# Dynamic convolution and wavelet mixing: the low part of the weights over stacked row pairs

## What was changed

The low weights no longer run over the same operand as the high ones. A second stacked operand `xp` holds, for each pair of rows, x's high part of one row over that of the next, and `wpair` holds the low weights so that one matmul takes both rows: 15 matmuls of 128 or 256 columns in a bank in place of 30 of 64 to 192. The product of the low weights with x's low part is gone. `xp` is filled by four more DMAs for each chunk, in rows of 114 float16. The experts' kernels are no longer all resident: three of them are loaded again for every image, onto the space of `Z` and `rt`, behind the second unit's mixing. VectorE takes one expert a step where it took two operations, and writes the low weights in two halves. The channel sums leave TensorE: VectorE reduces each bank, GpSimd accumulates, and a few narrow matmuls make the group sums. The bias rows go into 16 spare partitions of `x1`, so the separate bias matmul of each output step is gone.

```diff
+    rest[0:H] = S5 * S5 * np.eye(H)
     for part in range(4):
-        for cc in range(EG):
-            for q in range(4):
-                r = 16 * part + 4 * cc + q
-                uc[r] = S5 * 2 * s * u[q]
-                v[r, cc] = split(S5 * t[q])[part % 2]
-    c["b2u"], c["b2v"] = uc, v.reshape(64, EG * W)
+        for q in range(4):
+            for cc in range(EG):
+                uc[16 * part + 4 * cc + q] = S5 * 2 * s * u[q]
+            rest[H + 4 * part + q] = split(S5 * t[q])[part % 2]
+    c["b2u"], c["irest"] = uc, rest
...
         acc = squares[:, 2 * ROWS * C:3 * ROWS * C]
-        Z = sb("Z", [128, 2, 2, JG, ZW], fp16)
-        rt = sb("rt", [128, 2 * JG, NB, HALF], fp32)
+        ZN, RN = 2 * JG * ZW, 2 * JG * NB * HALF
+        zr = sb("zr", [128, ZN + RN], fp32)
+        Z = zr[:, 0:ZN].bitcast(fp16).rearrange("p (s d j n) -> p s d j n", s=2, d=2, j=JG)
+        rt = zr[:, ZN:ZN + RN].rearrange("p (j b i) -> p j b i", j=2 * JG, b=NB)
...
         O = sb("O", [H, 2, EG, W], fp32)
         wc = sb("wc", [128, TAPS], fp32)
-        w16 = sb("w16", [128, 2, TAPS], fp16)
+        cw_last = sb("cw_last", [128, TAPS], fp32)
+        w16 = sb("w16", [128, TAPS], fp16)
+        wpair = sb("wpair", [128, 3, 4, C], fp16)
...
-        junk = sb("junk", [128, C // 2], fp32)
+        bank_sum = sb("bank_sum", [W, 2, C], fp32)
+        acc_sum = sb("acc_sum", [W, C], fp32)
+        csum = sb("csum", [C, 2], fp32)
...
@@ -267,9 +276,21 @@
                         r0 = 1 + f * HALF + q * CH
                         sp.dma_start(xs[64 * part:64 * part + 64, r0:r0 + CH, :],
                                      xring[64 * f:64 * f + 64, q % 2, part, :, :]).then_inc(xs_in[q % 2], 16)
+                for odd in range(2):
+                    for f in range(2):
+                        m0 = (f * HALF + q * CH) // 2 + 1 - odd
+                        sp.dma_start(xp[64 * odd:64 * odd + 64, m0:m0 + CH // 2, :],
+                                     xring[64 * f:64 * f + 64, q % 2, 0, 1 - odd:CH:2, :]).then_inc(xs_in[q % 2], 16)
+
+            def load_experts():
+                sp.dma_start(cw, A["cw"][:, 0:(NEXP - 1) * TAPS]).then_inc(cw_in, 16)
 
             def store_and_split(n, u, p, after, nn):
 
+                if p == 1:
+                    sp.wait_ge(S["m1_done"], (u + 1) * NG)
+                    sp.wait_ge(S["r_lo"], (u + 1) * NG)
+                    load_experts()
                 for e in range(NE):
                     sp.wait_ge(S["o_ready"], u * NE + e + 1)
                     sp.dma_start(outv[bass.ds(n, 1), :, e * EG + p * PC:(e + 1) * EG + p * PC, :].rearrange("a h c w -> (a h) c w"),
...
@@ -295,16 +316,25 @@
                 sp.dma_start(k[name][:], A[name]).then_inc(S["stats_in"], 16)
             for name in late_loads:
                 sp.dma_start(k[name][:], A[name]).then_inc(S["consts_in"], 16)
+            sp.dma_start(cw_last[:], A["cw"][:, (NEXP - 1) * TAPS:NEXP * TAPS]).then_inc(cw_in, 16)
+            sp.wait_ge(S["setup_chain"], N_SETUP)
+            load_experts()
             sp.wait_ge(S["pads"], 1)
             for q in range(NCH):
                 stack_chunk(0, q)
+            sp.wait_ge(S["bias_lo"], 1)
+            rows = x1w[:, 0:C * H].rearrange("p (g c h) -> p g c h", c=EG, h=H)
+            for part in range(4):
+                for c in range(EG):
+                    sp.dma_start(rows[H + 4 * part:H + 4 * part + 4, :, c, :],
+                                 bias_parts[16 * part + 4 * c:16 * part + 4 * c + 4, :, :]).then_inc(S["bias_rows"], 16)
             with sp.Fori(0, B) as b:
                 nxt = (b + 1) % B
                 measure_loads(nxt, b + 1)
...
-                       start=first and part == 0, stop=last and part == 1, skip_group_check=True)
-                return i
-
             def conv_bank(kk, slot):
 
-                n, last = 0, 6 * (ROWS + 2) - 1
                 for row in range(ROWS + 2):
                     lo, hi = max(row - 2, 0), min(row, ROWS - 1)
                     for dx in range(3):
                         w0 = (dx * 3 + lo - (row - 2)) * C
-                        for part in range(2):
-                            i = mm(PS[:, 6 + slot, lo * C:(hi + 1) * C], xsw[:, bass.ds((kk * ROWS + row) * WP + dx, LW)],
-                                   w16[:, part, w0:w0 + (hi - lo + 1) * C], start=(n == 0), stop=(n == last),
-                                   skip_group_check=True)
-                            n += 1
+                        mm(PS[:, 6 + slot, lo * C:(hi + 1) * C], xsw[:, bass.ds((kk * ROWS + row) * WP + dx, LW)],
+                           w16[:, w0:w0 + (hi - lo + 1) * C], start=(row == 0 and dx == 0), stop=False, skip_group_check=True)
+                for m in range(ROWS // 2 + 1):
+                    lo, hi = max(2 * m - 2, 0), min(2 * m + 1, ROWS - 1)
+                    t0 = lo - (2 * m - 2)
+                    for dx in range(3):
+                        i = mm(PS[:, 6 + slot, lo * C:(hi + 1) * C], xpw[:, bass.ds((kk * (ROWS // 2) + m) * WP + dx, LW)],
+                               wpair[:, dx, t0:t0 + hi - lo + 1, :], start=False, stop=(m == ROWS // 2 and dx == 2),
+                               skip_group_check=True)
                 i.then_inc(S["conv_done"], 1)
 
             def column_step(u, p, s, bank, depth):
...
@@ -464,12 +490,12 @@
                 if e >= 2:
                     pe.wait_ge(S["o_ready"], u * NE + e - 1)
                 bank = F_BANKS[e % 2]
-                mm(PS[0:H, bank, 0:EG * W], b2U[:, p * NE + e, :], k["b2v"][:], start=True, stop=False,
-                   skip_group_check=True)
                 for c in range(EG):
-                    for dpart in range(2):
-                        mm(PS[:, bank, 112 * c:112 * c + 112], x1_channel(dpart, p * PC + e * EG + c),
-                           k["icol"][:, 336:448], start=False, stop=False, skip_group_check=True)
+                    ch = p * PC + e * EG + c
+                    mm(PS[:, bank, 112 * c:112 * c + 112], x1w[:, bass.ds(ch * H, LW)], k["irest"][:], start=(c == 0), stop=False,
+                       skip_group_check=True)
+                    mm(PS[:, bank, 112 * c:112 * c + 112], x1_channel(1, ch), k["irest"][0:W, :], start=False, stop=False,
+                       skip_group_check=True)
 
             def cols_bands(u, e):
...
@@ -581,7 +607,7 @@
             attention_hidden(0)
             attention_logits(0)
             pe.wait_ge(S["setup_chain"], N_SETUP)
-            pe.wait_ge(S["bias_lo"], 1)
+            pe.wait_ge(S["bias_rows"], 16 * 4 * EG)
             pe.wait_ge(S["consts_in"], 16 * len(late_loads))
             pe.wait_ge(S["pads"], 2)
             first_bank(0)
...
@@ -591,32 +617,37 @@
                 conv_bank(1, 1)
                 for kk in (2, 3):
                     chunk_in(b, kk + 1)
-                    if kk == 2:
-                        pe.wait_ge(S["x1_lo"], b * NCONV + 1)
+                    pe.wait_ge(S["x1_sum"], b * NCONV + kk - 1)
                     conv_bank(kk, kk % 2)
-                    pe.wait_ge(S["x1_lo"], b * NCONV + kk)
-                    channel_sums(kk - 2, first=(kk == 2))
 
                 def conv(kk, o, t):
+                    pe.wait_ge(S["x1_sum"], b * NCONV + kk - 1)
                     conv_bank(kk, o)
-                    pe.wait_ge(S["x1_lo"], b * NCONV + kk)
-                    channel_sums(kk - 2)
                 chunk_in(b, NCH - 2)
                 chunk_in(b, NCH - 1)
                 pe.nop(nofuse=True)
                 straight(4, NCONV, conv)
-                channel_sums(NCONV - 2)
                 pe.wait_ge(S["m0_diag"], b + 1)
                 mm(PS[:, 5, 0:C], ones32[0:C, :], m0d[:], start=True, stop=True)
                 pe.wait_ge(S["x1_lo"], (b + 1) * NCONV)
-                channel_sums(NCONV - 1, last=True).then_inc(S["sums_done"], 1)
+                pe.wait_ge(S["x1_sum"], (b + 1) * NCONV - 1)
                 for s in range(4):
                     column_step(u0, 0, s, S1_BANKS[s], 0)
+                column_step(u0, 0, 4, S1_BANKS[0], 4)
                 pe.wait_ge(S["acc_done"], (b + 1) * NCONV)
+                mm(PS[0:C, 1, 0:1], acc_sum[:], ones32[:, 0:1], start=True, stop=True, skip_group_check=True)
                 for r in range(ROWS):
-                    i = mm(PS[:, 1, 0:C], ones32[:], acc[:, r * C:(r + 1) * C], start=(r == 0), stop=(r == ROWS - 1))
-                i.then_inc(S["sumsq_done"], 1)
-                for s in range(4, NS1):
+                    i = mm(PS[0:C, 1, 1:2], acc[:, r * C:(r + 1) * C], ones32[:, 0:1], start=(r == 0), stop=(r == ROWS - 1),
+                           skip_group_check=True)
+                i.then_inc(S["sums_done"], 1)
+                for s in range(5, 8):
+                    column_step(u0, 0, s, S1_BANKS[s % 4], 4)
+                pe.wait_ge(S["g_chain"], b * G_LINKS + G_SUMS)
+                for p in range(UNITS):
...
@@ -848,40 +879,43 @@
 
```

(122 more changed lines are left out.)

10 lines of the change are left out of this document (2 added, 8 removed).

## The program it belongs to

```python
# x: (16, 64, 112, 112) float32
x = x + conv_part(gn(x))     # gn: 32 groups of 2 channels, mean and variance over group and image
x = x + wavelet_part(gn(x))

def conv_part(x):            # dynamic convolution, K = 4 experts, 3x3, 64 -> 64 channels
    pooled = mean(x, (2, 3))
    aw = softmax(relu(pooled @ att_w1.T) @ att_w2.T, axis=1)
    out = conv(x, conv_w.reshape(4 * 64, 64, 3, 3), padding=1)
    return einsum('bkohw,bk->bohw', out.reshape(B, 4, 64, H, W), aw)

def wavelet_part(x):         # one level of a dual-tree wavelet, both ways
    yl, yh = dtcwt_fwd(x)    # filters of 13 and 19 taps over columns, then rows; 6 complex bands
    # complex two-layer block mixing of the channels of yh (4 blocks of 16), relu between
    return dtcwt_inv(yl, yh2)
```

## The kernel as it stood

| | before |
|---|---|
| median of 3 runs | 4071.04 us (4069.76 to 4076.81) |
| profiled execution, its own time | 4074.83 us |
| its span | 4073.0 us |
| granted TensorE clock, mean | 0.996 |
| PE matmul busy | 3786.0 us (93%) |
| PE weight load busy | 3284.2 us (81%) |
| VectorE busy | 2530.2 us (62%) |
| ScalarE busy | 2056.0 us (50%) |
| GpSimd busy | 1506.0 us (37%) |
| DMA | 197314 packets, 225.24 MB, mean 55 GB/s |

### One profiled run, no edit

One profiled execution on the slowest core, in us unless ns is written; L12 is line 12 of the kernel. 1 busy time (PEld: TensorE's weight loads), 2 busy tenths in 40 slices (PEclk: granted clock), 3 DMA queues, 4 the chain that ended last, 5 costly groups with the idle time before them and its releaser, 6 DMA issues.

```text
span 4073.0 us, 152984 instructions
## 1 busy us (share of the span) xinstructions
PE 3786.0 (93%) x63236; PEld 3284.2 (81%) x63236; DVE 2530.2 (62%) x4308; ACT 2056.0 (50%) x3740; POOL 1506.0 (37%) x1193
## 2 busy tenths in 40 slices
PE   5999999999999999999999999999999999999999
PEld 5788797887878779787887878878788787887877
DVE  4765747657476564766747567475674756747476
ACT  2554636546265463645636456363553635536355
POOL 3433424344243442434325344252432424334243
PEclk9999999999999999999999999999999999999999
DMA  4121221212212122120222202222031220312212
GB/s 121 26 72 45 55 73 32 72 34 55 73 36 73 29 55 77 50 59 25 57 75 54 59 20 66 66 54 64 18 76 53 55 64 23 75 49 55 68 29 71
DMA packets 197314, 225.24 MB, mean 55 GB/s; under 512 B 135184, under 2 KB 166816, under 8 KB 196512
## 3 DMA queue, kind: packets, MB, share of 16 engines
q1 hardware_dynamic: 196640, 215.51, 20.6%
HBM read 108.49 MB, written 51.38 MB: 39 GB/s over the span
## 4 chain that ended last, share of the span: by engine, by line
issue 45%; POOL 26%; PE 24%; DVE 2%; POOLq 1%; ACT 1%; SPq 0%; DMA 0%; DVEq 0%
POOL R L1153 11%; POOL Y L1145 6%; PE PS L458 6%; PE PS L481 4%; POOL TL L1172 4%; PE PS L348 3%; POOL RP L1163 3%; PE PS L444 2%; PE PS L471 2%; PE PS L453 2%; PE PS L467 1%; ACT rt L676 1%; DVE R L785 1%; PE PS L422 1%; PE PS L366 1%
## 5 line engine op out<-in xcount | busy, mean ns | idle before, releaser
L348 PEld LDWEIGHTS PS<-w,xs 128*128 128x128 f16 x13500 | 934.1, 98 | 75.3 <-issue 24.2
L348 PE MATMUL PS<-w,xs 128*128 128x192 f16 (+2 forms) x13500 | 944.6, 231 | 29.3 <-issue 13.0
L1153 POOL TENSOR_TENSOR R<-rt,R 128x672 f16<-128x672 f32 x416 | 607.3, 1460 | 695.1 <-DVE R L949 695.1
L785 DVE TENSOR_TENSOR Y<-PS,Y 128x256 f32 (+3 forms) x896 | 457.2, 552 | 205.5 <-ACT Y L684 204.3
L676 ACT ACTIVATE rt<-PS,b1s 128x448 f32<-128x448 f32 (+1 forms) x896 | 435.9, 539 | 204.5 <-POOL R L1153 171.8
L651 ACT CAST x<-PS 112x512 f32 (+1 forms) x224 | 131.1, 585 | 805.2 <-PE PS L348 805.2
L785 DVE TENSOR_TENSOR x<-PS,x 112x512 f32 (+1 forms) x224 | 154.7, 691 | 604.2 <-ACT Y L657 557.6
L1157 POOL TENSOR_TENSOR xring<-xc,xring 128x896 f16<-128x896 f32 x112 | 204.8, 1828 | 847.9 <-ACT xring L707 847.9
L1145 POOL TENSOR_TENSOR Y<-Y 112x512 f32<-112x512 f32 x208 | 263.8, 1268 | 637.7 <-ACT Y L657 637.7
L401 PE MATMUL PS<-Z,m1w 64*128 64x336 f16 x5376 | 466.3, 305 | 19.6 <-ACT rt L676 17.8
L942 DVE SCALAR_TENSOR_TENSOR Z<-PS,scol,Z 128x672 f16<-128x672 f32 x448 | 407.6, 913 | 102.5 <-ACT Z L668 98.6
(11 more groups left out here) (125 smaller groups left out, 7140.6 us busy)
## 6 DMA issues: line engine op xcount, KB each, us to landing
xc<-in_x SPq DMA_DIRECT2D x448, 224.0 KB, 3.5
xs<-xring SPq DMA_DIRECT2D x476, 114.0 KB, 2.5
out<-O SPq DMA_DIRECT2D x256, 196.0 KB, 2.5
Y<-in_x SPq DMA_DIRECT2D x14, 224.0 KB, 5.5
k_cw<-in_cw SPq DMA_DIRECT2D x1, 1152.0 KB, 5.2
xc<-in_m1raw SPq DMA_DIRECT2D x1, 256.0 KB, 2.6
rt<-in_m2raw SPq DMA_DIRECT2D x1, 128.0 KB, 2.5
k_m1s<-in_m1s SPq DMA_DIRECT2D x1, 128.0 KB, 2.6
```

The lines of the kernel that those rows point to most:

```text
L348: i = mm(PS[:, 6 + slot, lo * C:(hi + 1) * C], xsw[:, bass.ds((kk * ROWS + row) * WP + dx, LW)], w16[:, part, w0:w0 + (hi - lo + 1) * C], ...
L785: return v.tensor_tensor(o, a, b_, op)
L1153: v.tensor_tensor(bands(slot, 1), rt[:, :, :, :], bands(slot, 0), ALU.subtract).then_inc(S["r_lo"], 1)
```

## A guess before measuring

The prediction took TensorE to bound the convolution, with every column taken from it won. From 4071 us it took 320 us of gains and added 50 us coming back: about 3800 us, range 3725 to 3890 us.

## On the chip

The edit saved 4.7% of the run time.

The kernel took 3882.95 us (median; 3877.38 to 3891.51) against 4073.8 us before: a ratio of 0.9534, with a 95% interval of 0.9522 to 0.9547. It is 191 us faster. The forecast was 3800 us, with a range of 3725 to 3890 us.

The account below looks back on a forecast made before the run.

Parts of the forecast that it names:

- what comes back: Losses set against the gains, 50 us: bank hand-over 10 us, late stores or chunks 30 us, longer start 10 us.
- TensorE sets the pace, and its columns are the gain: Convolution: TensorE always busy, 0.42 ns a column; a bank falls from 10,240 to 7,680 columns, 242 us in 224 banks.
- The sum of the gains: Whole kernel: 242 us from banks, 48 us from bias matmuls and 30 us from column filters, about 320 us.
- The banks: Convolution banks: each goes from about 4.33 us to about 3.2 us, 1.08 us less, 242 us in 224 banks.
- The bias matmuls: Output steps: 448 columns, 256 times, at 0.42 ns are saved, 48 us; their profiled 393 ns contain overlap with neighbours.
- The column filters: Column filters, VectorE the busy engine: two 691 ns reductions and picks leave, about 2 us an image, 30 us saved.
- late stores or chunks may cost 2 us an image, 30 us: Inverse stages: short, many row transfers and the experts' reload, where DMA share touches 0.88, may cost 30 us.
- The bank hand-over: Convolution: copy, square, low part and reduction, 2.57 us, just fit the other bank's 3.2 us; 10 us allowed.
- The start: Start of the kernel: it becomes longer and may cost 10 us.
- The rival that did not come: Both inverse stages: short packets saturate DMA engines, 32 stages lose about 350 us, about 4100 us; chance of slower 0.04.

## Afterwards

### Why the prediction was right in its mechanism and short in what comes back

**TensorE sets the pace, and its columns are the gain: right.** The forecast was that in the convolution TensorE is busy all the time and that every column taken from it is won at 0.42 ns, 242 us in 224 banks. With the low weights undone alone, at 1,536 columns more in each bank, the kernel took 3938.2 us, where the same kernel with merged low weights and no pair transfers took 3806.5 us: 132 us against the 143 us that the columns make. The rest of the change (channel sums and bias matmuls off TensorE, the experts' reload) made 4072 into 3938 us, 134 us. The main cause of the faster kernel is that TensorE does less: its busy time fell by 330 us, from 3786.0 to 3455.7 us.

**The sum of the gains: two terms were wrong and cancel, which is luck.** The forecast's gains add up to 320 us: 242 from the banks, 48 from the bias matmuls and 30 from the column filters. The banks came near their price: without the pair transfers, 13 banks took 45.8 us in place of 59.4 us, 1.05 us less for each, against 1.08 us forecast. The bias matmuls were priced at 0.42 ns a column, 0.19 us each, 48 us in all, on the argument that their 393 ns in the profile contained overlap with their neighbours. In the trace one holds TensorE for 0.33 us, 83 us for 256, and the first unit's inverse stage, which lost eight of them, went from 36.0 to 33.2 us. Why a column of theirs costs more is open. The column filters were to become 2 us an image shorter, 30 us, since VectorE does fewer reductions there. In one image VectorE's work there did fall, from 11.8 to 10.6 us, but the stage became 0.65 us longer, 12.67 to 13.32 us, about 10 us in all: TensorE now waits 1.1 us an image (17.9 us) at their start for the low part of the last bank. Before, two channel sums stood in front of that point, and TensorE waited 0.2 us there in one image of the trace; that they covered the wait is an argument from this. The wait is 17.9 us without the pair transfers too, so it isn't theirs; it was not tried alone.

**What comes back: the mis-sized term.** The forecast allowed 50 us, and 141 us came back as idle time of TensorE. In it, "late stores or chunks may cost 2 us an image, 30 us" was the line that failed most, in size and in kind. Leaving out the pair transfers took 76 us off the kernel (3882.95 to 3806.5 us). The forecast feared the DMA engines' share, which touched 0.88 before; but with a quarter of the packets in each pair transfer and the same number of transfers the time fell by only 11 us, to 3872.2 us. What counts is the queue that issues them, one after another: four pair transfers take 2.6 to 3.8 us of it for each chunk, behind 2.4 us and more for the stacked rows, and the next chunk's load stood behind both. VectorE then waited 124 us in all for chunks in its normalising step, and the low part of `I`, which TensorE needs, stood behind that step in VectorE's order (44.6 us of TensorE's waits). With the chunk load issued ahead of the stacking, and every byte kept, the wait for chunks was gone and the kernel took 3826.5 us. So 56 of the 76 us are the place of one load in one queue.

Not all of the 76 us is waiting. 55 us are idle time of TensorE, and 21 us are busy time for the same matmuls: behind some of the waits the granted clock fell. Behind one of 3.02 us it was 0.57 for 4 us, and 20 matmuls took 2.03 us in place of 1.15 us. The forecast had no term for this.

On this queue's issuing the Trainium skill, in "DMA: Bandwidth & Descriptors", section "Issuing engines are not separate DMA queues", says that starting transfers from several engines only saves the sequencer's time to initiate them, which is usually small beside the transfer. In this trace it was not small: 0.62 us an issue against 2.2 us to the landing of a pair transfer, and eight issues ahead of the load.

**The bank hand-over: right in size.** The forecast added copy, square, low part and a reduction, 2.57 us, and set them against another bank's 3.2 us. The reduction took 680 ns, and TensorE was busy for 6.00 of 6.00 us in the middle of a convolution. The waits for bank sums, 27.0 us where banks and channel sums had waited 13.4 us for the low part before, are 14 us more against the 10 us allowed. In one image of the trace the wait of 2.0 us is at the head of the convolution. VectorE stands there for 2.9 us before its first instruction of the image, waiting for nothing that the profile shows; it does so in the kernel before too (40 us in 15 images in both), where the longer banks and channel sums probably left room for it.

**The start: the size short.** The forecast allowed 10 us. The first image's convolution ends 13.6 us later than before, though its 14 banks are some 15 us shorter by the forecast's price; so the late start costs about 29 us, an estimate. The first bank waits 44.9 us for bias rows that are issued behind 56 stacking transfers. On the queue the 28 new pair transfers of the first image take about 18 us and the 16 transfers of the bias rows 11 us, which together make 29 us. With the bias rows issued first, 8 us were gained: the stacking and the first chunk, on the same queue, hold the next banks.

**The rival that did not come:** DMA engines full of short packets, and 4100 us. In mid-convolution their share was 0.29. It reached 0.89 in the second unit's inverse stage, but even there the order of issue alone gave back most of the loss: the stage takes 34.3 us an image, 31.1 us with the load issued first and 30.8 us without the pair transfers.

**Open:** the 20 us between the kernel without pair transfers and the one with the load first, of which the waits for bank sums (36.5 against 24.2 us) and for the pairs (10.3 us) show most, were not taken further apart. The experts' reload was not tried alone.

### What to carry to other kernels

Price a matmul that goes by the time from its start to the next start in the trace, and not by its columns alone. Price a new transfer by three numbers: its bytes, its packets, and the time it holds the queue that issues it; then look at what is issued behind it and who waits for that in order. Put the loads that an in-order engine will stand for ahead of transfers that nobody needs soon. When TensorE's share of a stage falls, waits that its work covered, at the head and the tail of a stage, come into the open, and they have to be counted beside the columns saved. A wait of TensorE can cost more than itself: look at the granted clock behind it.

### What the runs showed of the hardware

The time to issue a transfer on this queue did not follow its size. Pair transfers of 256 short rows took 620 ns each (median), of 64 short rows 597 ns, stacked-row transfers of 114 KB 595 ns, loads of 224 KB 539 ns and stores of 196 KB only 323 ns. In the kernel after, all stretched to 1.5 us and more at times (longest 2.2 us). At the start, with nothing else being issued, 16 small transfers of bias rows (14 KB each) took 11.05 us of the queue, 0.69 us each.

The clock: behind a wait of TensorE of 3.02 us the granted clock was 0.57 from 1970 to 1974 us, and 1.00 again from 1974 to 1978 us. Over the whole kernel after it was 0.993, and 0.998 without the pair transfers.
